# Gate stage in crossed 64x64 blocks, the router's product from unscaled images, and the third norm's squares on ScalarE

## The chip, the cores and the metric

The kernel runs as one program on all 8 cores of one Trainium2 chip. Every core works through all 32 images up to the recurrent stage (the mixing runs over the batch), and then finishes its own 4 images. The cores exchange nothing. The metric is device time in microseconds of the slowest core. Engines are called TensorE (PE in the profile), VectorE (DVE), ScalarE (ACT), GpSimd (POOL) and SyncE (SP), whose queue issues the transfers.

## The reference, cut to what matters

```python
h = patches @ W.T + b + pos                       # 32 images, 1024 tokens + 1 class token, 64 channels
# L0 attention (its scan is cancelled by a group norm with groups of one element):
g = layernorm(h) @ wg
h = h + (gn_bias * silu(g)) @ wo + bias
# L0 ffn, "mixture of depths": 511 of 1025 tokens of each image pass the MLP
x = layernorm(h)
weights = x @ wr + br                             # the router: one number for each token
sel_idx = top_k(weights, 512)[:511]
y = gelu(x[sel] @ w1 + b1) @ w2 + b2              # 64 -> 256 -> 64
h = h + x.at[sel].set(y * weights[sel])  (+ x where not selected)
# L1: a tanh recurrence over the 32 images on layernorm(h), then attention and a
# mixture of 8 experts on the core's own images
```

With a group of one channel the group norm gives its bias alone, so the scan drops out and the gate stage is what the two lines with `g` say.

## The kernel before, in words

**Layout.** An image is a tile of 128 partitions by 514 columns: partitions 0 to 63 hold the 64 channels of one half of its tokens, 64 to 127 those of the other half, and the columns are two pieces (`q` = 0, 1) of 257. `HC` holds the 32 images with their channel mean taken out, `R` the 4 own images as they are, `XN` the scaled (normed) images. PSUM is four tiles `S[0]` to `S[3]` of two banks each (`front_ps` in the profile).

**Norms.** There are three in this part (`n` = 0, 1, 2), each a chain over groups of 16 images: squares of the images (`sq`, four buffers, so the squares of four images wait for the `sums` of the four before), `sums` on TensorE into `S[3]`, `take` (a copy) and `root` (Ln, Exp with a table load) on ScalarE, `cut3` on VectorE (four instructions that split the inverse deviation in three bfloat16 parts), `spread_it` on TensorE (spreads an image's row over the 128 partitions), and `scale` on VectorE (image times spread row, into `XN`). The squares are on ScalarE for norm 0, on GpSimd for the first 28 images of norms 1 and 2 (`square_early`, line 237; `LATE` says from which image on it is ScalarE, line 231).

**Stages of the front phase**, in order of time on the profiled core:

- Embedding, up to about 66 us. TensorE multiplies the patches, VectorE adds the positions.
- Gate stage, about 68 to 150 us, 32 images. For image `r` TensorE issues: the product with `wg` into `S[0]`, once the SiLU of image `r-1` has read `S[0]`; the spread of image `r+11` into `S[2]`; the product with `wo` of image `r-1` into `S[1]`, once VectorE has added image `r-2` from `S[1]` to the stream (`add_y`, line 707). `wg` and `wo` are 128x128 matrices with the 64x64 weight twice on the diagonal (`diag2`), so one image takes two matmuls of 257 columns in each product (four in the profile, as float32 goes in two). In images 2 to 5 a `centre_own` product and its copy on ScalarE come in, and from image 7 on a `sums` every fourth image. At image 2 and at image 26 (`ROOT_AT`) VectorE does a `cut3`; the second waits for two table loads and `root` on ScalarE.
- Router stage, about 150 to 183 us. TensorE issues the spreads of norm 1 for all images, and, six images behind (`WLAG`), the router's product from pairs of normed images in `XN` (line 474, accumulated in `S[3]`). VectorE scales; GpSimd adds `XN` to the stream (line 673), image by image as it is scaled.
- Selection and MLP, about 183 to 339 us. For each image TensorE does four `widen` (64 to 256 channels, `S[0]` and `S[1]` in turn) and four `narrow` of the image before (into `S[2]`), all in 64x64 blocks; ScalarE does four GELUs (line 623) and a copy with bias (line 633), which ends the image before; so the copy in MLP image 1 is that of image 0, and there are 33 turns, 0 to 32. Meanwhile VectorE finds the 511th largest weight by bisection over the 31 bits, 34 steps in all. Each step needs a count over partitions from TensorE (`top_total`, line 350), which is written into TensorE's order at every third or fourth place, an image having eight, from place 4 on (`TOP_AT` = 4). When it is done, the selected weights go to DRAM and come back spread over partitions (SyncE's queue), and VectorE multiplies and adds (`weigh`, `end`, lines 793 and 799), which lets GpSimd square the images of norm 2; their `sums` stand behind MLP images 23 to 31 (`SUM_AT`), and the four `centre_own` in image 21 (`CENTRE_AT`).
- Recurrence, about 340 to 400 us, and the back phase (attention and experts of the own images) to the end. The change does not touch them.

Everything is an order written out by hand for each engine, with semaphores between.

## Time and profile before

| | |
|---|---|
| time, median of 3 runs | 833.19 us (828.82 to 839.98) |
| profiled execution, own time | 832.26 us |
| its span on the slowest core (core 4) | 830.5 us |
| spans of the other cores | 811.7 to 829.1 us |
| TensorE busy, share of the span | 729.2 us, 88% |
| VectorE, ScalarE, GpSimd busy | 66%, 47%, 22% |
| mean granted clock of TensorE, core 4 | 0.911 of 2.4 GHz |

TensorE's share is that of a pipelined engine whose matmul ends are modelled: 88% does not say that it never waits. The other 1.8 us of the execution lie around the span. All times in the rows below are of core 4, in microseconds from the start of the span.

### The profile page before, as it was taken

The page shows a single profiled execution, that of the slowest core. Times are in us where ns is not written, and L with a number is a line of the kernel's source. Part 1 is how long each engine was busy: PE and PEld are TensorE (multiplying, and loading weights), DVE is VectorE, ACT ScalarE, POOL GpSimd, SP SyncE. Part 2 cuts the span into 40 slices and gives each one's busy share as a digit, 9 for nine tenths or more (in the row PEclk, how much of TensorE's full clock was granted, in tenths as well). Part 3 has the DMA queues.
Part 4 walks back from the last instruction along what each step waited for, and adds up shares of the span by engine and source line. Part 5 has one row for each costly group of instructions (what it writes and reads, how often), then busy time and mean ns, then how long its engine had stood idle before and what let it go on. Part 6 is the DMA issues. An engine that isn't in the chain of part 4 may idle for free. (4 is left out here: it accounts for less than half of the span.)

```text
span 830.5 us, 19595 instructions; the slowest of 8 cores (811.7 to 830.5 us)
## 1 busy us (share of the span) xinstructions
PE 729.2 (88%) x8128; PEld 425.8 (51%) x8128; DVE 548.7 (66%) x1029; ACT 392.2 (47%) x657; POOL 181.2 (22%) x154
## 2 busy tenths in 40 slices
PE   5988998796999999699686699898989879998998
PEld 4755775344665545264454444444444335555554
DVE  1575654766553983364367788788873558998886
ACT  2444224314777766577543145455445644333332
POOL 0001434792000375000415711121113210000000
PEclk9999999898999998688776599999997879999999
DMA  7530000000002540000416504040000000000000
GB/s 190 140 99 1 1 1 1 1 1 2 2 3 83 171 139 27 1 3 2 121 73 116 104 2 60 1 59 1 1 2 2 1 1 3 2 15 15 3 15 14
DMA packets 18536, 30.68 MB, mean 37 GB/s; under 512 B 5678, under 2 KB 7728, under 8 KB 18320
## 3 DMA queue, kind: packets, MB, share of 16 engines
q1 hardware_dynamic: 17872, 28.37, 14.0%
q8 instruction: 65, 1.06, 0.5%
q10 hardware_dynamic: 576, 1.05, 0.3%
q14 instruction: 23, 0.19, 0.1%
HBM read 25.80 MB, written 3.55 MB: 35 GB/s over the span
## 5 line engine op out<-in xcount | busy, mean ns | idle before, releaser
L1597 DVE TENSOR_REDUCE mx<-pair 114x1 f32<-114x456 f32 (+3 forms) x188 | 108.1, 606 | 24.8 <-PE pair L1439 12.5
L1578 ACT ACTIVATE prob<-pair 128x684 f32<-128x684 f32 (+5 forms) x144 | 82.2, 596 | 82.6 <-PE pair L1488 59.1
L623 ACT ACTIVATE gelu_out<-front_ps,b 128x514 f32<-128x514 f32 x128 | 84.9, 691 | 74.5 <-PE front_ps L485 45.9
L237 POOL TENSOR_TENSOR sq<-HC 128x514 f32<-128x514 f32 x56 | 64.7, 1180 | 219.8 <-ACT HC L334 167.7
L1718 PE MATMUL pair<-HN,ex_w 64*64 64x257 f32 x1408 | 99.5, 396 | 0.5 <-ACT sq L1804 0.5
L1804 ACT ACTIVATE sq<-pair 128x514 f32<-128x514 f32 x88 | 52.8, 600 | 93.2 <-PE pair L1718 93.2
L1436 PE MATMUL pair<-k_stack,q_stack 96*114 96x456 bf16 (+3 forms) x240 | 75.8, 352 | 12.6 <-DVE mx L1597 7.1
L485 PE MATMUL front_ps<-XN,w 64*64 64x257 f32 x1024 | 82.6, 400 | 0.7 <-ACT gelu_out L623 0.7
L1835 DVE TENSOR_TENSOR ex_hu<-sq,pair 128x514 f32<-128x514 f32 x88 | 60.5, 688 | 13.6 <-PE pair L1718 8.6
L1718 PEld LDWEIGHTS pair<-HN,ex_w 64*64 64x64 f32 x1408 | 47.1, 135 | 43.0 <-DVE ex_hu L1835 29.3
L501 PE MATMUL front_ps<-gelu_out,w2c 64*64 64x257 f32 x896 | 68.6, 394 | 0.2
L1485 PE MATMUL pair<-q_stack,k_stack 98*128 98x342 bf16 (+8 forms) x288 | 61.6, 287 | 5.2 <-ACT prob L1578 2.6
L1847 DVE TENSOR_TENSOR ex_hu<-ex_hu,pair 128x514 f32<-128x514 f32 x88 | 60.8, 691 | 6.0 <-PE pair L1718 3.2
L1737 PE MATMUL pair<-ex_hu,ex_w 64*64 64x257 f32 x704 | 54.7, 380 | 5.6 <-DVE ex_out L1824 5.4
L1436 PEld LDWEIGHTS pair<-k_stack,q_stack 96*114 96x114 bf16 x240 | 32.3, 139 | 50.7 <-DVE mx L1597 38.1
L322 DVE TENSOR_TENSOR XN<-HC,front_ps 128x514 f32<-128x514 f32 x64 | 42.3, 686 | 24.2 <-PE front_ps L97 24.2
L485 PEld LDWEIGHTS front_ps<-XN,w 64*64 64x64 f32 x1024 | 36.4, 136 | 25.5 <-ACT gelu_out L623 16.7
L1502 PE MATMUL pair<-prob,v 128*32 128x342 f32 (+8 forms) x576 | 49.5, 417 | 0.0
L1696 POOL TENSOR_TENSOR lden<-two,lden 128x342 f32<-128x342 f32 x12 | 11.0, 913 | 158.9 <-DVE lden L1661 158.9
L530 PE MATMUL front_ps<-XN,w_ih 64*64 64x257 f32 x256 | 42.5, 457 | 1.0 <-DVE XN L319 0.8
L501 PEld LDWEIGHTS front_ps<-gelu_out,w2c 64*64 64x64 f32 x896 | 32.8, 135 | 19.2 <-ACT XN L633 6.4
L539 PE MATMUL front_ps<-XN,w_hh 64*64 64x257 f32 x248 | 40.8, 448 | 1.2 <-ACT XN L654 1.1
(224 smaller groups left out, 1307.1 us busy)
## 6 DMA issues: line engine op xcount, KB each, us to landing
gelu_out<-in_patches SPq DMA_DIRECT2D x16, 393.5 KB
silu_sel_hid<-sel_rows SPq DMA_DIRECT2D x32, 128.5 KB, 3.2
sel<-sel_rows SPq DMA_DIRECT2D x32, 128.5 KB, 3.3
q_stack<-parts_d SPq DMA_DIRECT2D x24, 128.5 KB, 4.2
parts_d<-part SPq DMA_DIRECT2D x12, 192.8 KB, 6.0
k_stack<-parts_d SPq DMA_DIRECT2D x24, 64.2 KB, 4.5
ex_w<-in_ex_w SPq DMA_DIRECT2D x2, 704.0 KB, 7.5
out<-ex_out ACTq DMA_DIRECT2D x4, 257.0 KB, 2.6
```

What stands on the lines that cost most here:

```text
L237: nc.gpsimd.tensor_tensor(sq[r % NSQ][:], HC[:, r, :, :], HC[:, r, :, :], op=ALU.mult).then_inc(squared[n], 1)
L485: last = nc.tensor.matmul(S[n % 2][rows(z), h, 0:CH], w1[rows(h), 128 * m + 64 * z:128 * m + 64 * z + 64], XN[rows(h), i, q, :], start=Tru ...
L501: last = nc.tensor.matmul(S[2][rows(h), q, 0:CH], (w2 if own(x) else w2c)[rows(z), m, :], gelu_out[rows(z), x % 2, m, q, h, :], start=turn ...
L623: nc.scalar.activation(gelu_out[:, i % 2, m, q, :, :], S[(4 * i + k) % 2][:, :, 0:CH], ACT.Gelu_apprx_tanh, bias=b1[:, m:m + 1]).then_inc( ...
L1436: last = nc.tensor.matmul(to, Q[g][0:HD * NT, h, TB * t:TB * t + TB], K[g][0:HD * NT, h // 2, s:s + w], start=True, stop=not edge)
L1485: last = nc.tensor.matmul(slot[0:m, z, 0:w], K[i % 3][:, kv, SB * s:SB * s + m], Q[i % 3][:, 2 * kv + z, t0:t0 + w], start=True, stop=not ...
L1578: nc.scalar.activation(prob[(u // 2) % 3][0:m, 2 * kv:2 * kv + 2, 0:w], ps[n % 2][0:m, :, 0:w], ACT.Exp, scale=0.25).then_inc(expd, 1)
L1597: nc.vector.tensor_reduce(out, places[(NU * x + n) % len(places)][0:TB, 0:nh * w].rearrange("p (h n) -> p h n", h=nh), axis=AX.X, op=ALU.m ...
L1718: last = nc.tensor.matmul(out[64 * c:64 * c + 64, h, 0:CH], w[64 * h:64 * h + k, 128 * t + 64 * c:128 * t + 64 * c + 64], x[64 * h:64 * h ...
L1737: last = nc.tensor.matmul(yp[64 * h:64 * h + 64, q, 0:CH], w2[64 * z:64 * z + 64, t, :], hu[2 * (tile % 3) + q][64 * z:64 * z + 64, h, :], ...
L1835: nc.vector.tensor_tensor(buf[:], sl[n % 2][:], up[:, :, 0:CH], ALU.mult).then_inc(gated, 1)
L1847: nc.vector.tensor_tensor(buf[:], buf[:], wp[:, :, 0:CH], ALU.mult).then_inc(weighted, 1)
```

## The change

1. **Gate stage.** `wg`, `wo`, `woc` and `woT` become 128x64 (the weight stacked twice). Each product is four matmuls of 64x64 blocks: for piece `q` and half `h`, rows `h` of the array and output partitions `h^q`. So the two halves of piece 1 are swapped in the SiLU tile, and the second product swaps them back. The spreads of images 11 to 31 in this stage take 64x64 blocks too.
2. **Router.** The product is taken from `HC`, before the scaling, at set places among the spreads (`PAIRS_AT`), and the inverse deviations of the images are brought to the same rows by one product with a selection matrix `own_row` (`router_root`). VectorE copies that from PSUM, multiplies and adds the bias, where before it only added the bias. GpSimd's adds change `HC` in place, so each waits until the product has read its pair (`w_pairs`). The first `widen` waits for the last scales, where before the router's tail stood between.
3. **Selection.** The sign is applied by a `tensor_tensor` with a broadcast operand, where before it was a `tensor_scalar` (line 762). `TOP_AT` goes from 4 to 8, so the first count stands at place 8 of the MLP's order instead of place 4.
4. **Third norm.** The squares of images 0 to 27 go from GpSimd to ScalarE, placed behind the GELUs of MLP images 21 to 31 (`SQUARE_AT`, up to four in an image). `CENTRE_AT` goes from 21 to 20, and the `sums` to images 21, 23, 25, 27, 29, 30, 31.

```diff
-TOP_AT = 4
-CENTRE_AT = 21
-SUM_AT = [23, 25, 26, 27, 28, 30, 31]
+TOP_AT = 8
+CENTRE_AT = 20
+SUM_AT = [21, 23, 25, 27, 29, 30, 31]
+SQUARE_AT = {21: (0, 1, 2, 3), 22: (4, 5), 23: (6, 7), 24: (8, 9, 10), 25: (11,), 26: (12, 13, 14), 27: (15,), 28: (16, 17),
+             29: (18, 19), 30: (20, 21, 22, 23), 31: (24, 25, 26, 27)}
+PAIRS_AT = {4: 2, 7: 2, 9: 4, 12: 2, 15: 2, 18: 2, 21: 2}
+ROW_ROOT_AT = 9
...
-            if n < 2:
+            if n == 1 or m < B - LAG + AHEAD:
                 mm2(nc, slot, pick[:, r % GROUP, :], thirds[r // GROUP]).then_inc(spread[n], 1)
                 return
...
+                def gate(r):
+
+                    for q in range(2):
+                        for h in range(2):
+                            last = nc.tensor.matmul(S[0][rows(h ^ q), q, 0:CH], wg[rows(h), :], XN[rows(h), r, q, :],
+                                                    start=True, stop=True)
+                    last.then_inc(g_ready, 1)
+
+                def gated_out(r):
+
+                    for q in range(2):
+                        for h in range(2):
+                            last = nc.tensor.matmul(S[1][rows(h), q, 0:CH], (wo if own(r) else woc)[rows(h ^ q), :],
+                                                    silu[r % 2][rows(h ^ q), q, :], start=True, stop=True)
+                    last.then_inc(y_ready, 1)
...
-                        mm2(nc, S[0], wg[:], XN[:, r, :, :]).then_inc(g_ready, 1)
+                        gate(r)
...
-                        mm2(nc, S[1], (wo if own(r - 1) else woc)[:], silu[(r - 1) % 2]).then_inc(y_ready, 1)
+                        gated_out(r - 1)
...
+                def router_pair(j):
+
+                    for q in range(2):
+                        at = 31 - 16 * (1 - q) - j
+                        for z in range(2):
+                            last = nc.tensor.matmul(S[3][rows(z), 0, 0:CH], wr[:, at:at + 64], HC[:, 2 * j + z, q, :],
+                                                    start=j == 0 and q == 0, stop=j == B // 2 - 1 and q == 1)
+                    last.then_inc(w_pairs, 1)
+
+                def router_root():
+
+                    pe.wait_ge(rs_done[1], 2)
+                    for g in range(2):
+                        for q in range(2):
+                            at = 24 - 8 * g - 16 * (1 - q)
+                            last = nc.tensor.matmul(S[3][:, 1, 0:CH], own_row[:, at:at + 128], rs[g][:, q, :],
+                                                    start=g == 0 and q == 0, stop=g == 1 and q == 1)
+                    last.then_inc(w_rooted, 1)
+
+                pe.wait_ge(copied[1], BO)
+                j = 0
+                for i in range(B):
+                    spread_it(pe, i, 1, i)
                     if i == 2:
                         sums(pe, B // TILES_ - 1, 1)
...
+                    for _ in range(PAIRS_AT.get(i, 0)):
+                        if j == 0:
+                            pe.wait_ge(in3, 16 * len(third))
                             pe.wait_ge(var_taken[1], 2)
...
+                        router_pair(j)
+                        j += 1
+                    if i == ROW_ROOT_AT:
+                        router_root()
...
+                    if n < 2:
+                        pe.wait_ge(normed[1], B - 1 + n)
...
+                            if k < len(SQUARE_AT.get(i, ())):
+                                square(act, SQUARE_AT[i][k], 2)
...
                     pool.wait_ge(normed[1], i + 1)
+                    pool.wait_ge(w_pairs, i // 2 + 1)
                     nc.gpsimd.tensor_tensor(stream(i), stream(i), XN[:, i, :, :], op=ALU.add).then_inc(x_added, 1)
 
-                for r in range(LATE[2]):
-                    square_early(pool, r, 2)
...
-                dve.wait_ge(w_summed, 1)
-                then(v.tensor_scalar(wts[:], S[3][:, 0, 0:CH], br[:, 0:1], None, ALU.add))
+                dve.wait_ge(w_pairs, B // 2)
+                dve.wait_ge(w_rooted, 1)
+                then(v.tensor_copy(u, S[3][:, 1, 0:CH]))
+                then(v.tensor_tensor(wts[:], S[3][:, 0, 0:CH], u, ALU.mult))
+                then(v.tensor_tensor(wts[:], wts[:], br[:].broadcast_to([128, CH]), ALU.add))
...
-                then(v.tensor_scalar(u, wts[:], sgn[:, 0:1], None, ALU.mult))
+                then(v.tensor_tensor(u, wts[:], sgn[:].broadcast_to([128, CH]), ALU.mult))
```

## Rows read from the trace of the kernel before

**Rows 1.** Timeline of TensorE, gate stage (start, us, engine, line, operation)

```profile
95.14 1.11 PE L97 MATMUL front_ps<-silu_sel_hid,woc 128*128 128x257 f32 x4
96.09 1.03 PE L97 MATMUL front_ps<-XN,wg 128*128 128x257 f32 x4
96.96 0.38 PE L97 MATMUL front_ps<-rstd_thirds,pick 128*128 128x257 bf16 x2
97.19 1.11 PE L97 MATMUL front_ps<-silu_sel_hid,woc 128*128 128x257 f32 x4
```

**Rows 2.** Timeline of VectorE, gate stage: adds of images 2, 7, 19, 25, 26, 31

```profile
79.29 0.75 DVE L707 SCALAR_TENSOR_TENSOR R<-front_ps,attn_b,R 128x514 f32<-128x514 f32 x1
...
92.20 0.75 DVE L707 SCALAR_TENSOR_TENSOR HC<-front_ps,attn_bc,HC 128x514 f32<-128x514 f32 x1 [0.18 <-PE front_ps L97]
...
120.10 0.75 DVE L707 SCALAR_TENSOR_TENSOR HC<-front_ps,attn_bc,HC 128x514 f32<-128x514 f32 x1 [0.18 <-PE front_ps L97]
...
133.27 0.75 DVE L707 SCALAR_TENSOR_TENSOR HC<-front_ps,attn_bc,HC 128x514 f32<-128x514 f32 x1 [1.29 <-PE front_ps L97]
...
139.16 0.74 DVE L707 SCALAR_TENSOR_TENSOR HC<-front_ps,attn_bc,HC 128x514 f32<-128x514 f32 x1
...
149.41 0.75 DVE L707 SCALAR_TENSOR_TENSOR HC<-front_ps,attn_bc,HC 128x514 f32<-128x514 f32 x1 [1.33 <-PE front_ps L97]
```

**Rows 3.** Timeline of ScalarE, gate stage, one SiLU

```profile
97.16 0.60 ACT L595 ACTIVATE silu_sel_hid<-front_ps 128x514 f32<-128x514 f32 x1 [1.45 <-PE front_ps L97]
```

**Rows 4.** Timeline of TensorE, products in 64x64 blocks of the MLP

```profile
268.32 0.66 PE L485 MATMUL front_ps<-XN,w 64*64 64x257 f32 x8
268.80 1.05 PE L501 MATMUL front_ps<-gelu_out,w2c 64*64 64x257 f32 x16
```

**Rows 5.** Windows: us, busy of PE, PEld, DVE, ACT, POOL, then granted clock, DMA, GB/s

```profile
136.00:150.00 14.00, 10.51 (x60) 6.78 (x52) 7.44 (x9) 5.17 (x9) 4.31 (x4) 1.00 0.01 2
...
154.00:161.00 7.00, 2.88 (x23) 1.33 (x22) 6.89 (x8) 1.35 (x2) 7.00 (x5) 0.86 0.00 0
161.00:166.00 5.00, 4.99 (x22) 2.04 (x24) 3.53 (x6) 0.00 (x0) 5.00 (x5) 0.51 0.01 3
```

**Rows 6.** Timeline of TensorE, end of the router's product

```profile
179.56 3.69 PE L474 MATMUL front_ps<-XN,wr 128*64 128x257 f32 x32
```

**Rows 7.** Timeline of VectorE, first scales of the router stage, start of the selection

```profile
150.65 4.29 DVE L322 TENSOR_TENSOR XN<-HC,front_ps 128x514 f32<-128x514 f32 x7
...
183.30 0.49 DVE L755 TENSOR_SCALAR token_w<-front_ps,br 128x257 f32<-128x257 f32 x1 [2.57 <-PE front_ps L474]
...
185.95 6.38 DVE L762 TENSOR_SCALAR rstd<-token_w,top_sgn 128x257 f32<-128x257 f32 x1
```

**Rows 8.** Timeline of GpSimd, adds of the images

```profile
156.56 35.62 POOL L673 TENSOR_TENSOR HC<-HC,XN 128x514 f32<-128x514 f32 x28
```

**Rows 9.** Timeline of ScalarE, MLP: copies in images 1, 19, 20, 21, 32, GELUs, late squares

```profile
198.62 0.68 ACT L633 ACTIVATE XN<-front_ps,b 128x514 f32<-128x514 f32 x1
...
270.94 0.68 ACT L633 ACTIVATE XN<-front_ps,b2c 128x514 f32<-128x514 f32 x1
...
274.87 0.68 ACT L633 ACTIVATE XN<-front_ps,b2c 128x514 f32<-128x514 f32 x1
...
283.32 0.69 ACT L633 ACTIVATE XN<-front_ps,b2c 128x514 f32<-128x514 f32 x1
...
287.84 1.27 ACT L623 ACTIVATE gelu_out<-front_ps,b 128x514 f32<-128x514 f32 x2
...
338.33 0.69 ACT L633 ACTIVATE XN<-front_ps,b2c 128x514 f32<-128x514 f32 x1 [3.81 <-PE front_ps L501]
...
341.53 2.18 ACT L231 ACTIVATE sq<-HC 128x514 f32<-128x514 f32 x4
```

**Rows 10.** Timeline of TensorE, the third of the seven sums of norm 2

```profile
306.45 1.08 PE L252 MATMUL front_ps<-sq,average 128*32 128x257 f32 x16 [1.91 <-POOL sq L237]
```

**Rows 11.** Timeline of VectorE, an end beside a square of GpSimd

```profile
293.69 1.53 DVE L799 TENSOR_TENSOR HC<-HC,XN 128x514 f32<-128x514 f32 x1
```

More of the change, by code:

```diff
@@ L151, in front_phase @@
         tokb = P.sb(c, "tokb", [128, 1])
-        wg, wo, woc, woT = (P.sb(c, n, [128, 128]) for n in ("wg", "wo", "woc", "woT"))
+        wg, wo, woc, woT = (P.sb(c, n, [128, D]) for n in ("wg", "wo", "woc", "woT"))
         gnb, ab, abc = (P.sb(c, n, [128, 1]) for n in ("gnb", "attn_b", "attn_bc"))
@@ L160, in front_phase @@
         wr, br = P.sb(c, "wr", [128, 95]), P.sb(c, "br", [128, 1])
+        own_row = P.sb(c, "own_row", [128, 152])
         average = P.sb(c, "average6", [128, TILES_, 32])
@@ L170, in front_phase @@
                   (w2T[:], A["w2T"]), (b2[:], A["b2"])]
-        third = [(w1[:], A["w1"]), (w2[:].rearrange("p m d -> p (m d)"), A["w2"]), (b1[:], A["b1"]), (wr[:], A["wr"]), (br[:], A["br"]),
+        third = [(w1[:], A["w1"]), (w2[:].rearrange("p m d -> p (m d)"), A["w2"]), (b1[:], A["b1"]), (wr[:], A["wr"]), (br[:], A["br"]), (own_row[:], A["own_row"]),
                  (same[:], A["same"]), (before[:], A["before"]), (w_x[:], A["w_ih"]), (w_h[:], A["w_hh"]),
@@ L401, in later_products @@
                     pe.wait_ge(in2, 16 * len(second))
-                    nc.tensor.matmul(S[2][:, 0, 0:128], woT[:], centre, start=True, stop=True)
+                    for h in range(2):
+                        nc.tensor.matmul(S[2][rows(h), 0, 0:D], woT[rows(h), :], centre[rows(h), rows(h)], start=True, stop=True)
                     for m in range(2):
@@ L460, in _ @@
                 pe.wait_ge(y_added, B)
-                for i in range(B + WLAG):
-                    if i < B:
-                        spread_it(pe, i, 1, i)
+                def router_pair(j):
[5 more added lines that the diff above has]
+                    last.then_inc(w_pairs, 1)
@@ L470, in _ @@
                             pe.wait_ge(var_taken[1], 2)
-                        for q in range(2):
-                            at = 31 - 16 * (1 - q) - x // 2
-                            for z in range(2):
-                                last = nc.tensor.matmul(S[3][rows(z), 0, 0:CH], wr[:, at:at + 64], XN[:, x - 1 + z, q, :],
-                                                        start=x == 1 and q == 0, stop=x == B - 1 and q == 1)
-                last.then_inc(w_summed, 1)
+                        router_pair(j)
@@ L1913, in layouts @@
     r["tokb"] = col(f["L0_tok_b"])
-    r["wg"], r["wo"], r["woT"] = diag2(f["L0_attn_wg"]), diag2(f["L0_attn_wo"]), diag2(f["L0_attn_wo"].T)
+    r["wg"], r["wo"], r["woT"] = (np.tile(w, (2, 1)) for w in (f["L0_attn_wg"], f["L0_attn_wo"], f["L0_attn_wo"].T))
     r["gnb"], r["attn_b"] = col(f["L0_attn_gn_bias"]), col(f["L0_attn_bias"])
@@ L1974, in tables @@
     r["pick"] = z.reshape(128, GROUP * 128)
+    row, z = p[p % 8 < 2], np.zeros((128, 152), np.float32)
+    z[row, 24 + 64 * (row // 32 % 2) + 32 * (row % 8) + 2 * (row % 32 // 8) + row // 64] = 1.0
+    r["own_row"] = z
     image, order = 2 * (p % 16) + p // 64, p // 16 % 4 ^ 1
```

15 lines of the change are left out of this document (7 added, 8 removed).

## The prediction, as it was made

> **What bounds the kernel now.** I read the span and clocks of the cores, then the timeline of each engine through the front phase, since the change ends where the recurrence begins; what comes later counts as unchanged.
>
> *Gate stage.* TensorE goes round without a gap: from one `wo` product to the next are 2.05 us, made of 0.95 for that product, 0.87 for the `wg` product and 0.23 for the spread [rows 1]. A second loop is just as long: `wo` product 1.11, VectorE's add 0.75 from the same PSUM tile [rows 2], and 0.19 of handing over make 2.05 too. So cutting TensorE's work helps only as far as this loop shrinks with it. The stage runs from the add of image 2 at 79.29 to that of image 31 at 149.41. Twelve images take 27.90 (7 to 19): 9.30 for four, hence 4 x 2.05 and 1.10 for one `sums`. Between images 25 and 26 stand 5.89, in which ScalarE takes the root and VectorE cuts it [rows 2].
>
> *Router stage.* VectorE scales an image in 0.61 [rows 7], but TensorE has, beside two spreads, a router's pair of some 0.92 [rows 6], so TensorE sets the pace, and four pairs are still left behind the last spread [rows 6]. The weights are read at 183.30 [rows 7]. In the middle TensorE was 2.88 us busy in 7, and then had half its clock (0.51, the 1.2 GHz level) while it was wholly busy for 5 us [rows 5].
>
> *Start of the MLP.* The sign product at 185.95 took 6.38 for 257 columns [rows 7]; it ended at 192.33, and GpSimd's unbroken row of adds at 156.56 + 35.62 = 192.18 [rows 8]. TensorE's second count stands behind it in order, and with it the MLP: the copy in MLP image 1 comes at 198.62 [rows 9].
>
> *End of the MLP.* A plain image is 3.93 (270.94 to 274.87), bounded by TensorE. From 270.94 to the last copy at 338.33 are 67.39 for 13 turns [rows 9], of which 51.1 are plain time, 4.5 the four centre products (the third turn, 8.45), and the rest seven `sums` and waits like the 1.91 for GpSimd's squares [rows 10].
>
> **The change, part by part.**
>
> *1. Gate stage.* Where four blocks of 64x64 cover the array, a product of the same 514 columns starts 0.48 behind the one before and lasts 0.66 [rows 4]. I price the gate products like that; crossed as they are, each uses all four blocks. TensorE's turn becomes 0.48 + 0.23 + 0.48 = 1.19. The loop over `S[1]` becomes 0.66 + 0.75 + 0.19 = 1.60, that over `S[0]` 0.66 + 0.60 of SiLU [rows 3] + 0.19 = 1.45. So the add loop sets 1.60, not TensorE. In a turn with `sums` TensorE needs 0.48 + 1.02 + 0.48 + 0.23 = 2.2 without being covered whole; I take 2.1, so four images 6.9 for 9.30. Sum: images 7 to 19 save 3 x 2.4 = 7.1; 19 to 25 (13.17, one `sums`) become 5 x 1.6 + 1.9 = 9.9, saving 3.2; 25 to 26 saves nothing, as ScalarE's root and VectorE's cut follow each other there; 26 to 31 (10.25) become 8.0, saving 2.2; 2 to 7 (12.91) have three turns with a centre product of 0.87, about 2.07 each, a plain one and one with `sums`, 9.9, saving 3.0; filling the stage saves 1.2 (two `wg` and one `wo` product). Together **17**. GpSimd's squares keep up: four in some 4.1 and a `sums` of 1.1 are under 6.9 (estimate from 1.0 each; its adds, the nearest rows, are 1.27 [rows 8]). Bounds: no gain if the blocks went one after another; 24 if only TensorE counted (28 turns at 0.86). Kept as 8 and 20.
>
> *2. Router.* TensorE: 22 spreads (5 to 6), `sums` 1.0, 16 pairs at 0.92 to 1.0, the root product 1.7 (four matmuls of 128x128 at 0.43, half of 0.87 [rows 1]): 24 in all. The pairs no longer hang on scales, so they fill the cut that left it idle, and the slow clock there goes. From 150.2, the end of the last add (149.41 + 0.75) [rows 2], that gives 174.5 for the last pair; then ten spreads go at VectorE's 0.61, so the last scale ends at 181. Against 183.3 that is 2 earlier. VectorE's start of the selection has two operations more, 0.9. GpSimd's adds start when the second image pair is read, and 32 at 1.27 end near 196 instead of 192.
>
> *3. The stall.* The sign product is now a `tensor_tensor`. The nearest row for one with two SBUF inputs beside GpSimd is 1.53, of twice the columns [rows 11]: it waited for one GpSimd instruction, not for the row of them. So I price it, and the bias sum, at 0.43 + 0.9 each. The sign product then costs 1.3 instead of 6.4. MLP turn 0 takes 3.4 (four GELUs behind four `widen`), turn 1 4.0, with some 0.7 of waiting at the first two counts, which the shift to place 8 covers for the most part: the copy in turn 1 comes at 181.3 + 0.6 + 3.4 + 4.0 = 189.3, for 198.62 [rows 9]. Parts 2 and 3 together save **9.3**. Bounds 0 and 11.
> The trace gives no such wait for the sign product's new form directly. The Trainium skill, SBUF — State Buffer, § Who interferes with whom, says that a VectorE instruction with two SBUF inputs contends with a GpSimd instruction that reads SBUF, just as a two-port `tensor_scalar` does, and that the loser is blocked fully. By it the new form is not free of the wait; whether it waits for one add or for all is the second rival.
>
> The half image by which the last count is later (four places, 2.0) moves the selected weights: they were back 17 us behind the end of the selection for four own images; the centre products of turn 20 then have 2 us to spare (estimate from the same timeline), so I cost it at nothing; without this cover it costs what it is late.
>
> *4. Third norm.* Four GELUs and a copy come 0.58 apart (two in 1.27), so 2.9 us of ScalarE in 3.93 [rows 9]; a square adds 0.54 (four in 2.18) [rows 9]. Counted by turn, those with one square stay with TensorE (3.9, with `sums` 4.8 to 4.9), with two 4.0, with three 4.5. In turns 21, 30 and 31 four squares stand before a `sums` of the same turn: TensorE waits for the last square, then does `sums` and a `widen` before ScalarE can go on: 4 x 0.58 + 4 x 0.54 + 1.0 + 0.66 + handing over = 6.3. From 270.94 on: centre turn 8.45; 6.3; 4.0; 4.9; 4.5; 4.8; 4.5; 4.8; 4.6; 4.9; 6.3; 7.9 (turn 31 and the last `narrow`): 66.0, and 0.6 since a turn's first GELU stands 0.58 behind the copy, 66.6 for 67.39. So I take **0** for this part: it trades waits for GpSimd for waits for ScalarE. Bounds -3 and +10 (each square 0.3 dearer, as by a handing over).
>
> *5. Loads* of weights are smaller by as much as `own_row` adds: nothing, they hide behind the embedding's patches, and without that cover would be under 0.5.
>
> Sum: 832.3 - 17 - 9.3 - 0 = **806**, against the profiled execution. The median of the runs, 833.2, is 0.9 above it, so nothing is added.
>
> **The rivals.**
>
> *A. As forecast*, 799 to 813. Chance 0.63.
>
> *B. The sign product still waits for the whole row of GpSimd's adds.* For it: the old one ended with that row to 0.15 us [rows 7, 8], the new has two SBUF inputs, and the row now ends near 196. Against it: the 1.53 [rows 11]. It would stand from 185 to 196; the copy of turn 1 comes at some 201, so part 2 and 3 lose 2 instead of saving 9.3: 817. Chance 0.10.
>
> *C. The gate products don't overlap as in the MLP*, or a handing over comes in between, since here each group stands alone behind a wait. For it: the turn rests on latencies, which I took from one row; against it: the MLP's groups of eight [rows 4]. At 1.85 a turn, 8 instead of 17: 815. Chance 0.11.
>
> *D. ScalarE sets the end of the MLP.* Each square costs 0.85 instead of 0.54: 28 x 0.3 = 8, so 814. Against it: four followed in 2.18 [rows 9]. Chance 0.12.
>
> *E. Slower: TensorE loses its clock.* Its work per turn falls from 2.04 in 2.05 to 1.19 in 1.60, and in the last ten spreads of the router stage to 0.23 in 0.61. The trace shows it at the 1.2 GHz level after 2.88 busy in 7 [rows 5]. At that level a turn is 2 x 1.19 = 2.4, and 31 turns with seven `sums` of 2.0 would make the stage some 15 longer instead of 17 shorter; pairs and spreads doubled make the router stage 52 instead of 33; less the 6 of the stall the whole is near 860. It decides from a turn in which the granted clock falls under about 0.75 on average. Against it: 10.51 busy in 14 kept 1.00 [rows 5], and the new turn is 0.66 + 0.66 + 0.38 of busy time in 1.60. Chance 0.04. A short fall only at the start of the MLP costs 1 to 2 and lies in A.
> The Trainium skill, TensorE: Matmul & The Clock Gate, § What's actually happening, has the clock follow how busy the array has been; by it a leaner stage risks its clock. The trace agrees for the idle stretch of the router stage alone (0.51).
>
> **How the numbers follow.** The likeliest is A: 806. The range takes in A, B, C and D and leaves out E and the tails: 798 to 819. What a measurement of this kernel can tell from no change is about 2%, 16.7 us, so faster means under 816.5: A and D whole, most of C, under half of B: 0.86. Within 2%: the rest of B and C and a part of E: 0.11. Slower: 0.03.
>
> **What would show it.** Gate stage: adds 1.6 apart and 6.9 for four images, granted clock 1.00; at 2.0 the blocks don't overlap. Router: last pair near 158 (17 earlier than 174.5), widen near 164. Sign product under 1.5 us and GpSimd's row ending near 179; if it is 8 to 10 us, B. Copy of turn 1 about 26 before 198.62. From the copy of turn 19 to the last: 64 to 69; over 73 is D. Then the recurrence about 26 earlier, with the rest unchanged. The forecast is wrong if the gate loop has a wait that I didn't see, or if the end of the MLP waits for VectorE's `end` of images that the squares now need earlier.

## The result and the profile after

The kernel after took 821.12 us (median of 4 runs, 818.17 to 825.27), the kernel before 831.28 beside it: ratio 0.9893, 95% interval 0.985 to 0.9935. Timed again on another chip it was 820.9 against 828.76, ratio 0.989 (0.9856 to 0.9925). So the change gains 1.1%: both intervals exclude no gain at all, but it is inside the 2% that count as no change here; forecast were 806 us and 3.2%, with a range of 798 to 819.

Where the time went, by stage, as medians over the eight cores of the profiled execution. Each stage is the distance between two instructions that both kernels have: the add of image 0 and of image 31 in the gate stage, ScalarE's copy in MLP turns 1, 19 and 32, VectorE's last add to `R`, and the end. In some executions the cores of one die have a lower granted clock and are longer; where a trace below is of such an execution, the other die's cores are called undisturbed.

| us | before | after | change | forecast |
|---|---|---|---|---|
| start to add of image 0 | 70.6 | 71.0 | +0.4 | -1.2 |
| gate stage, add 0 to add 31 | 76.6 | 64.1 | -12.5 | -15.8 |
| add 31 to copy of turn 1 (router, start of selection) | 49.2 | 52.4 | +3.1 | -9.3 |
| copy of turn 1 to copy of turn 19 | 72.3 | 72.3 | 0 | 0 |
| copy of turn 19 to the last | 65.5 | 66.4 | +0.9 | 0 |
| recurrence | 56.9 | 57.8 | +0.9 | 0 |
| the rest | 429.7 | 430.1 | +0.4 | 0 |
| span, median of cores | 821.7 | 814.9 | -6.8 | -26.3 |

The time is that of the slowest core. It stood 8.8 above the median core before (core 4, 830.5) and 3.2 after (core 6, 818.1). Before, half of that was the recurrence, 61.2 on core 4 for 56.9 on the median core, with 2.3 in the start and 1.9 in the end of the MLP, at a granted clock of 0.911; after, it was the rest, 433.4 for 430.1. The change touches neither the recurrence nor the rest. Between the medians of the runs the gain is 10.2, and 7.9 on the other chip.

The page of the kernel after: its first line, busy time, and the granted clock in 40 slices.

```profile
span 818.1 us, 20204 instructions; the slowest of 8 cores (808.2 to 818.1 us)
PE 694.5 (85%) x8414; PEld 388.7 (48%) x8414; DVE 543.2 (66%) x1031; ACT 402.7 (49%) x685; POOL 147.1 (18%) x126
PEclk9999998969999999899896599999999989999999
```

TensorE is 35 us less busy than before (729.2), but that sets two cores of different clock side by side; on the median core it is 694 for 712, so 18 less, and the span fell by 6.8: most of that work was no bound. GpSimd's 18% for 22% are the 28 squares it lost.

**The gate stage** does what was forecast, in kind. VectorE's timeline, core 6 (start, us, operation), adds of images 11 to 15:

```profile
94.70 0.75 DVE L751 SCALAR_TENSOR_TENSOR HC<-front_ps,attn_bc,HC 128x514 f32<-128x514 f32 x1
96.32 0.75 DVE L751 SCALAR_TENSOR_TENSOR HC<-front_ps,attn_bc,HC 128x514 f32<-128x514 f32 x1
97.94 0.75 DVE L751 SCALAR_TENSOR_TENSOR HC<-front_ps,attn_bc,HC 128x514 f32<-128x514 f32 x1 [0.23 <-PE front_ps L430]
99.57 0.75 DVE L751 SCALAR_TENSOR_TENSOR HC<-front_ps,attn_bc,HC 128x514 f32<-128x514 f32 x1 [0.27 <-PE front_ps L430]
101.99 0.75 DVE L751 SCALAR_TENSOR_TENSOR HC<-front_ps,attn_bc,HC 128x514 f32<-128x514 f32 x1
```

Plain turns are 1.62 (forecast 1.60; 2.05 in [rows 2]), the turn with `sums` is 2.42 (2.1), four images 7.29 (6.9; 9.30 before). The 0.66 that a group of eight products takes in the MLP [rows 4] holds here too. Three rows of the windows of that core answer to [rows 5]: us, busy of PE, PEld, DVE, ACT, POOL, granted clock, DMA, GB/s.

```profile
120.00:126.00 6.00, 2.43 (x36) 0.89 (x32) 4.15 (x6) 4.33 (x6) 2.52 (x2) 0.93 0.02 4
126.00:132.00 6.00, 5.20 (x44) 2.53 (x48) 1.98 (x4) 1.20 (x2) 2.08 (x2) 0.50 0.00 0
...
146.00:160.00 14.00, 14.00 (x112) 8.63 (x108) 11.07 (x17) 0.00 (x0) 14.00 (x12) 1.00 0.01 1
```

Behind the root at image 26, in which TensorE was 2.43 busy in 6, the clock is at the 1.2 GHz level (0.50) and three turns take 2.1 each instead of 1.62. In the router stage, where the kernel before showed 0.51 [rows 5], the clock is now 1.00.

**The wait moved.** The scales and the start of the selection on VectorE, core 6:

```profile
160.57 6.09 DVE L329 TENSOR_TENSOR XN<-HC,front_ps 128x514 f32<-128x514 f32 x10 [0.78 <-PE front_ps L97]
166.58 0.42 DVE L800 COPY rstd<-front_ps 128x257 f32<-128x257 f32 x1
167.03 0.43 DVE L801 TENSOR_TENSOR token_w<-front_ps,rstd 128x257 f32<-128x257 f32 x1
167.49 13.67 DVE L802 TENSOR_TENSOR token_w<-token_w,br 128x257 f32<-128x257 f32 x1
...
182.79 0.42 DVE L809 TENSOR_TENSOR rstd<-token_w,top_sgn 128x257 f32<-128x257 f32 x1
```

Beside it GpSimd adds images. Its timeline, then the waits of TensorE in the same stretch (who waited for whom, us in total, times, longest), then ScalarE's copy of turn 1, all of core 6:

```profile
145.74 35.14 POOL L719 TENSOR_TENSOR HC<-HC,XN 128x514 f32<-128x514 f32 x28
```

```profile
PE front_ps L357 <- DVE rstd L804: 11.2, 1, 11.2
```

```profile
187.91 0.68 ACT L678 ACTIVATE XN<-front_ps,b 128x514 f32<-128x514 f32 x1
```

The router stage itself is as forecast: scales end at 166.66, 31.4 behind the last add at 135.22, where 31 were forecast (150.2 to 181). The sign product (L809) takes 0.42, under the 1.5 that was to be the sign of success. But the bias sum (L802), a `tensor_tensor` too now, takes 13.67, from 167.49 to 181.16, and GpSimd's row ends at 145.74 + 35.14 = 180.88. It is the wait of [rows 7, 8], at an earlier instruction and twice as long, since VectorE now comes 13.4 us before the row's end and not 6.2. On all eight cores it is 13.67 to 13.70. The waits show what hangs on it: TensorE's first count, in order ahead of the MLP's products, stands 11.2 us, and the copy of turn 1 comes at 187.91.

### The profile page after: what moved, and what is told of

It reads as the page before. It is cut to its first block and busy times, and to the rows that moved or that the text cites. A ratio compares the mean times of both kernels' runs of the same rounds, so it can differ in the third digit from the quotient of the medians.

```text
span 818.1 us, 20204 instructions; the slowest of 8 cores (808.2 to 818.1 us)
## 1 busy us (share of the span) xinstructions
PE 694.5 (85%) x8414; PEld 388.7 (48%) x8414; DVE 543.2 (66%) x1031; ACT 402.7 (49%) x685; POOL 147.1 (18%) x126
## 5 line engine op out<-in xcount | busy, mean ns | idle before, releaser
L1483 PE MATMUL pair<-k_stack,q_stack 96*114 96x456 bf16 (+3 forms) x240 | 76.6, 357 | 14.3 <-DVE mx L1644 6.9
L544 PE MATMUL front_ps<-gelu_out,w2c 64*64 64x257 f32 x896 | 66.5, 384 | 0.2
L1532 PE MATMUL pair<-q_stack,k_stack 98*128 98x342 bf16 (+8 forms) x288 | 61.2, 284 | 5.9 <-ACT prob L1625 3.1
L236 ACT ACTIVATE sq<-HC 128x514 f32<-128x514 f32 x68 | 40.2, 628 | 26.1 <-PE front_ps L259 25.4
L242 POOL TENSOR_TENSOR sq<-HC 128x514 f32<-128x514 f32 x28 | 29.0, 1061 | 100.2 <-ACT HC L341 79.0
L1356 POOL MEMSET k_stack<- 2x2056 bf16 x3 | 5.4, 1806 | 207.4 <-POOLq L70 207.2
L1532 PEld LDWEIGHTS pair<-q_stack,k_stack 98*128 98x128 bf16 (+1 forms) x288 | 27.2, 104 | 25.7 <-ACT prob L1625 9.7
```

The costliest lines, as they stand in the source:

```text
L544: last = nc.tensor.matmul(S[2][rows(h), q, 0:CH], (w2 if own(x) else w2c)[rows(z), m, :], gelu_out[rows(z), x % 2, m, q, h, :], start=turn ...
L1483: last = nc.tensor.matmul(to, Q[g][0:HD * NT, h, TB * t:TB * t + TB], K[g][0:HD * NT, h // 2, s:s + w], start=True, stop=not edge)
L1532: last = nc.tensor.matmul(slot[0:m, z, 0:w], K[i % 3][:, kv, SB * s:SB * s + m], Q[i % 3][:, 2 * kv + z, t0:t0 + w], start=True, stop=not ...
```

## The experiments

Where a time stands without a ratio, the kernel ran once, and the reading rests on the trace.

**1. Take the second SBUF tensor away from the bias sum and the sign product.** A `tensor_scalar` that also writes an accumulator does the same with one tensor from SBUF and one value for each partition.

```
-then(v.tensor_tensor(wts[:], wts[:], br[:].broadcast_to([128, CH]), ALU.add))
+then(v.tensor_scalar(wts[:], wts[:], br[:, 0:1], None, ALU.add, ALU.add, accum_out=count[:]))
-then(v.tensor_tensor(u, wts[:], sgn[:].broadcast_to([128, CH]), ALU.mult))
+then(v.tensor_scalar(u, wts[:], sgn[:, 0:1], None, ALU.mult, ALU.add, accum_out=count[:]))
```

> The changed kernel with the bias sum and the sign product as tensor_scalar that also writes its accumulator. In the changed kernel the bias sum took 13.67 us and ended 0.3 after GpSimd's unbroken row of adds. Theory (the instruction waits for that whole row because it needs the path to SBUF that VectorE shares with GpSimd, and this form does not need it: line 757 of the kernel before took 0.42 beside the same row): both take under 0.6 us, the copy of MLP turn 1 comes 10 to 12 us earlier, the kernel takes about 810 us. Rival 1 (the weights are late for another reason, the wait only shows up there): the wait of about 13 us moves to the next instruction, no gain. Rival 2 (the gain is eaten at the end of the MLP, where the squares need VectorE's ends): under 4 us of gain.

828.4 against 842.46, ratio 0.9826 (0.9745 to 0.9906). The two instructions take 0.48 and 0.47, and the copy of turn 1 comes 13.0 us earlier (39.4 behind the last add). But ten of these are given back: on the undisturbed cores turns 1 to 19 take 81.7 to 82.3 instead of 72.3, all of it in the first of them. VectorE, core 4, the first two updates of the selection loop, which reads `kept` and `found` from SBUF:

```profile
174.68 7.71 DVE L818 SCALAR_TENSOR_TENSOR top_cand<-top_kept,top_found 128x1 int32<-128x1 int32 x1
...
183.78 0.16 DVE L818 SCALAR_TENSOR_TENSOR top_cand<-top_kept,top_found 128x1 int32<-128x1 int32 x1
```

One element for each partition, 7.71 us, up to the end of the row. The next instruction with two SBUF inputs took the wait over, and by then the MLP stood behind the loop's counts: on this core TensorE waits 7.4 us for the count's input. The same edit of the sign product alone in the kernel before:

> The kernel before with only its sign product (6.38 us) in the form that also writes the accumulator. Theory: 0.5 us, the MLP starts 6 us earlier and the kernel gains 6 to 8 us (about 0.992). Rival (the wait is hidden, as the end of the MLP waits for GpSimd's squares, which hang on the selection): under 2 us. Sets what the stall alone was worth before the change.

835.87 against 842.46, 0.9887 (0.9831 to 0.9943); the sign product takes 0.47 for 6.38, and the loop's first update, core 6, takes 4.23 and ends with the row, at 189.39 (GpSimd's last six adds below):

```profile
185.16 4.23 DVE L771 SCALAR_TENSOR_TENSOR top_cand<-top_kept,top_found 128x1 int32<-128x1 int32 x1
```

```profile
181.96 7.41 POOL L673 TENSOR_TENSOR HC<-HC,XN 128x514 f32<-128x514 f32 x6
```

The copy of turn 1 is only 2.1 earlier. The medians lie 6.6 apart; what the rest of that comes from, the stages don't show.

**2. Is it size, or the broadcast operand?** Two sums of SBUF tensors, 514 and then 257 columns, no broadcast, stand ahead of the selection.

> The changed kernel with two sums of two SBUF inputs added on VectorE just before the weights are read, the first of 514 columns, the second of 257, neither with a broadcast operand; their results go to a buffer that nobody reads. The forecast took 1.53 us for such a sum beside GpSimd. Theory a (any such instruction waits for the row once it is unbroken): the first takes about 13 us and all after it are short. Theory b (a small or odd number of columns is what makes it wait): the first takes 1.5, the second about 12. Theory c (the broadcast operand is what makes it wait): both take 0.7 to 1.6 and the bias sum 11.

822.46. VectorE, core 6:

```profile
167.80 14.89 DVE L800 TENSOR_TENSOR sq<-sq 128x514 f32<-128x514 f32 x1
182.73 0.43 DVE L801 TENSOR_TENSOR sq<-sq 128x257 f32<-128x257 f32 x1
...
184.12 0.43 DVE L804 TENSOR_TENSOR token_w<-token_w,br 128x257 f32<-128x257 f32 x1
```

The first sum took the whole wait. The second and the bias sum (L804) took none, but the row had ended by then, so of size they show nothing; that comes from the instructions that did meet the row: 514 columns here (14.89), 257 with a broadcast operand in the kernel after (13.67), one in experiment 1 (7.71). So the first instruction of this kind waits, whatever its size, and nothing in the bias sum itself matters.

**3. Break the row.** In the first kernel GpSimd pauses at image 21 until the sign product is done; in the second it waits behind each add for its own semaphore.

```
 pool.wait_ge(w_pairs, i // 2 + 1)
+if i == 21:
+    pool.wait_ge(top, 9)
```

> The changed kernel, its VectorE instructions as they are, but GpSimd's row of adds pauses before image 21 until the sign product is done. Theory (the row holds VectorE off): the bias sum takes 0.43 to 1.6 us, the sign product 0.43, and the start of the MLP is as early as with the other form; the row then ends about 3 to 5 us later. Rival (the form with a broadcast operand is slow by itself): the bias sum stays at 13 us.

810.01, copy of turn 1 at 39.3, bias sum and sign product 0.43; but GpSimd stood still while these two ran (its adds end at 165.52 on core 6 and go on at 170.01), so they met no add at all. Behind the pause the row lasts 13.6 more, and now each L820 of the loop waits for one add and no longer. VectorE, core 6, the bias sum and two of the updates:

```profile
165.62 0.43 DVE L804 TENSOR_TENSOR token_w<-token_w,br 128x257 f32<-128x257 f32 x1
...
173.83 1.17 DVE L820 SCALAR_TENSOR_TENSOR top_cand<-top_kept,top_found 128x1 int32<-128x1 int32 x1
...
176.29 1.17 DVE L820 SCALAR_TENSOR_TENSOR top_cand<-top_kept,top_found 128x1 int32<-128x1 int32 x1
```

Five such waits put turns 1 to 19 at 76.0 (72.3). The other form:

> The kernel after, where GpSimd waits behind each of its 32 adds in the router's stage for that add's own semaphore, so that the row has a gap behind each instruction. Theories L and S alike (it is the unbroken row that shuts VectorE out): the bias sum takes 0.4 to 1.6 us instead of 13.7; each two-input instruction of the selection loop that meets the row waits for one add, about 1.1 us, as behind the pause. Copy of turn 1 some 12 us earlier, turns 1 to 19 in 74 to 77 us, 806 to 814 us in all. Rival (the lock goes by the number of adds still queued, not by gaps): the bias sum still takes over 10 us, 820 us.

811.54. Adds are 1.36 apart instead of 1.23, the bias sum waits 0.4 at most beside them, copy of turn 1 at 40.0, turns 1 to 19 in 74.1. Core 6:

```profile
174.37 0.79 DVE L803 TENSOR_TENSOR token_w<-token_w,br 128x257 f32<-128x257 f32 x1
```

No long wait was seen here without an unbroken row. The row alone is not enough for one: the 11 adds behind the pause were unbroken too.

**4. No second SBUF input anywhere.** As in 1, and both updates of the loop as `tensor_scalar` with `found` as a scalar for each partition:

```
-v.scalar_tensor_tensor(cand[:], kept[:], 1 << (BITS - 2 - n), found[:], ALU.bitwise_or, ALU.bitwise_or)
+v.tensor_scalar(cand[:], kept[:], 1 << (BITS - 2 - n), found[:, 0:1], ALU.bitwise_or, ALU.bitwise_or)
-then(v.tensor_tensor(found[:], kept[:], found[:], ALU.bitwise_or))
+then(v.tensor_scalar(found[:], kept[:], found[:, 0:1], None, ALU.bitwise_or))
```

> The kernel after, with every instruction of VectorE between the router's sum and the last step of the selection loop written so that it reads at most one operand from SBUF as a tensor: bias sum, sign product (both with an accumulator that is thrown away), and in the loop L818 and L821, which take found as a per-partition scalar. Theory 1, the wait hangs on two tensor operands from SBUF: none of these waits, copy of turn 1 some 13 us earlier than in the kernel after (39.4 us behind the last add of the gate stage instead of 52.4), the MLP's turns 1 to 19 in 72 to 73 us (82.3 where only the bias sum and the sign product were rewritten, 72.3 in the kernel after), so 802 to 806 us, ratio to before about 0.967. Theory 2, any instruction of VectorE that reads and writes SBUF in fp32 or int32 waits once the row of GpSimd is long: some other instruction takes 5 to 13 us in the stretch from 168 to 182 us and the time stays at 813 to 822.

808.87 (807.46 to 809.84) against 841.05, ratio 0.9617 (0.9584 to 0.965). VectorE and GpSimd, core 6:

```profile
167.47 0.48 DVE L802 TENSOR_SCALAR_CACHE_REDUCE token_w<-token_w,br 128x257 f32<-128x257 f32 x1
...
171.10 0.47 DVE L809 TENSOR_SCALAR_CACHE_REDUCE rstd<-token_w,top_sgn 128x257 f32<-128x257 f32 x1
...
173.19 0.21 DVE L818 TENSOR_SCALAR top_cand<-top_kept,top_found 128x1 int32<-128x1 int32 x1
```

```profile
145.71 35.25 POOL L719 TENSOR_TENSOR HC<-HC,XN 128x514 f32<-128x514 f32 x28
```

No wait is left beside a row of the same length, up to 180.96: copy of turn 1 at 39.4, turns 1 to 19 in 72.8. The Trainium skill, SBUF — State Buffer, § Who interferes with whom, says that a VectorE instruction with at most one SBUF input outside the two-port modes doesn't contend with GpSimd, and that the `tensor_scalar` that also writes out its accumulator can't enter such a mode. By that rule, the trace agrees: 0.48 with the accumulator, 6.38 without it [rows 7], beside the same kind of row. The loop's updates have no accumulator and don't wait either (0.21, one element for each partition); so the form without it waited at 257 columns of float32, and not at 128x1.

The same rewriting (sign product and loop) in the kernel before:

> The kernel before, where sign product and both updates of the selection loop read one SBUF tensor at most. If only the lock between VectorE and GpSimd holds the selection (sign product 6.4 us in before, and 4.1 us at the loop's L771 where the sign product alone was rewritten): 5 to 7 us less than before, copy of turn 1 some 2 us earlier and turns 1 to 19 unchanged or up to 1 us shorter in the first case only if the MLP waits for the selection. Rival (the MLP's first copy waits for GpSimd's adds and not for the selection): 0 to 2 us less.

822.65 against 828.76, 0.9915 (0.9883 to 0.9947); copy of turn 1 at 41.9 for 49.2, so 7.3 earlier, where the expectation had some 2. The wait was worth 6 to 7 us before, all of it on the path, as the forecast of part 3 had it.

**5. What each part is worth.** First the kernel after once more, then part 1 alone on the kernel before, then part 1 and the rewritten selection with the old router and third norm, and the kernel of experiment 4 again. The first two ran on one chip (before 828.76), the last two on another (829.5).

> The kernel after, unchanged, timed on the chip of the next three, so that it can be set against them and against before by rounds. 0.985 to 0.993 of before if the ratio first measured holds.

> The kernel before with part 1 alone: the gate's products and the late spreads in 64x64 blocks and the weights as 128x64 tensors; router, selection and third norm as before. If the gate stage of the kernel after shows what part 1 is worth (from the first add to the last 64.1 us instead of 76.6): 12 to 13 us less than before, ratio 0.985. The stage from the last add to the copy of turn 1 stays at 47 to 50 us. Rival (the gate stage is slow or fast only together with the new router stage, whose work begins under its end): under 9 us or over 15 us.

> The kernel before with part 1 (gate stage) and the selection rewritten as in the kernel above, but router and third norm as before. Copy of turn 1 at 42.2 us behind the last add (49.5 less the 7.3 that the rewriting gave in the kernel before), end of the MLP 65.2 as with part 1 alone: 6 to 7 us under part 1 alone, so 811, ratio 0.978. If the router's new form gains, as forecast, 2 to 3 us, the kernel above is faster by that less the 1.2 us that its end of the MLP costs: 1 to 2 us apart. Rival (router part worth nothing or less): this one is as fast or faster.

> The kernel after with one tensor operand from SBUF at most in every VectorE instruction of the selection's loop and head, again, beside the next kernel on one chip. If the wait for GpSimd's row is all that the forecast missed behind the gate stage: copy of turn 1 at 39.4 us behind the last add (forecast for the kernel after 39.9 = 49.2 less 9.3), and 12 to 13 us less than the kernel after, so a ratio of 0.973 to 0.976 where before is near 829 us. If 0.962 again, before and not this kernel is what differs from chip to chip.

| kernel | us | ratio to before | 95% | gate | 31 to copy 1 | turns 1 to 19 | end of MLP |
|---|---|---|---|---|---|---|---|
| after | 820.9 | 0.989 | 0.9856 to 0.9925 | 64.4 | 52.6 | 72.4 | 66.8 |
| part 1 alone | 817.63 | 0.9866 | 0.9834 to 0.9897 | 64.6 | 49.5 | 72.3 | 65.2 |
| part 1, selection rewritten | 812.89 | 0.9784 | 0.9721 to 0.9847 | 64.0 | 41.4 | 72.8 | 65.3 |
| after, selection rewritten | 809.88 | 0.9751 | 0.9703 to 0.9799 | 64.1 | 39.4 | 72.8 | 66.4 |

Part 1 alone has a lower median than the whole change: by the medians parts 2 to 4 as built cost 3.3 us, though the intervals overlap; the two stages that differ give +3.1 and +1.6. With the wait gone, the new router is worth 2.0 between the last add and the copy of turn 1, which is the 2 of the forecast, and the end of the MLP costs 1.1; of the totals the intervals overlap. The last kernel beats the kernels before and after; on the chip of experiment 4 the same code had 808.87 and a ratio of 0.9617, because there the kernel before took 841 instead of 829.

The third norm's squares back on GpSimd, with the old turns of its sums, in the kernel after:

> The kernel after, with the third norm's squares back on GpSimd (28) and ScalarE (4) and the sums at the old turns. If part 4 is worth nothing, as forecast (66.6 against 65.5 to 67.4 us from the copy of turn 19 to the last): 818 to 822 us, that stretch 65 to 68 us. If moving the squares to ScalarE costs: the stretch under 65 and the whole 1 to 3 us less than the kernel after. If it gains: over 68 and the whole over 823.

820.9; from the copy of turn 19 to the last 66.6 for 66.4, with waits for GpSimd's squares ahead of four `sums`, like [rows 10]; TensorE, core 6, the longest of them:

```profile
296.80 1.08 PE L257 MATMUL front_ps<-sq,average 128*32 128x257 f32 x16 [2.07 <-POOL sq L242]
```

So part 4 alone is worth nothing, as forecast. The rest of the distance to 65.3 must then come with the new router or the later places of the counts (`TOP_AT`); these weren't tried apart, and the cause isn't shown.

**6. When does a request wait for one add, and when for all?** A sum of two SBUF tensors, 128x1, goes behind single scales of the router stage, beside the row: five of them (images 12, 16, 20, 24, 28), one (20), one (24), two (20, 27). Times into the row count from GpSimd's first add to `HC`; its adds to `R`, some 5.6 us, stand before it without a gap. A request is an instruction of VectorE with two tensors from SBUF.

```
 scale(dve, i, 1, i)
+if i >= 12 and i % 4 == 0:
+    nc.vector.tensor_tensor(sq[1][:, 0, 0:1], sq[2][:, 0, 0:1], sq[3][:, 0, 0:1], ALU.add)
```

> The kernel after, with a 128x1 sum of two SBUF tensors on VectorE behind the scales of images 12, 16, 20, 24 and 28 of the router's stage, beside the row of GpSimd's adds. Theory L (a wait becomes long only where VectorE has asked for nothing of this kind for many of GpSimd's instructions): each probe takes under 1.5 us, the bias sum then under 1.6 us, the copy of turn 1 comes 40 to 46 us behind the last add of the gate stage instead of 52.4, and the whole takes 808 to 815 us. Theory S (an instruction that finds GpSimd's next adds all ready waits until the row is empty, whenever it comes): the first probe takes 10 us or more, the later scales wait behind it, and the time is 820 us or more.

827.09, two cores being late from a slower clock. On seven cores all five took 0.15 to 1.35, the bias sum 1.33 and the copy of turn 1 came at 41.6 on the undisturbed ones: theory L (the wait is long only after a long quiet), it seemed. But on core 6 the fourth took 9.92, 2.3 us behind the end of the third:

```profile
157.32 0.92 DVE L774 TENSOR_TENSOR sq<-sq 128x1 f32<-128x1 f32 x1
...
160.58 9.92 DVE L774 TENSOR_TENSOR sq<-sq 128x1 f32<-128x1 f32 x1
```

```profile
143.95 26.53 POOL L719 TENSOR_TENSOR HC<-HC,XN 128x514 f32<-128x514 f32 x21
171.18 1.27 POOL L719 TENSOR_TENSOR HC<-HC,XN 128x514 f32<-128x514 f32 x1 [0.70 <-DVE XN L329]
```

It ended at 170.50, when GpSimd had no scaled image left (143.95 + 26.53 = 170.48) and waited for the scales that stood behind this very instruction.

> The kernel after with one 128x1 sum of two SBUF tensors on VectorE, behind the scale of image 20 of the router's stage, some 12 us into GpSimd's row and some 11 us behind VectorE's last instruction that met it (cut3, 1.65 us). Theory L (long quiet, then shut out until the row breaks): the probe takes about 10 us, until GpSimd has added every image that was scaled, on all cores; the later bias sum waits for at most 1.4 us. Theory P (whether it waits for one add or for all hangs on where in an add it arrives): under 1.5 us on most cores, then 10 us or more at the bias sum.

820.85. After 11 us without a request, 13.4 us into the row, the probe waited for one add on every core; the bias sum, 7.5 us later, for all the rest, 13.65 to 13.71. Core 4:

```profile
159.36 0.92 DVE L774 TENSOR_TENSOR sq<-sq 128x1 f32<-128x1 f32 x1
167.74 13.71 DVE L804 TENSOR_TENSOR token_w<-token_w,br 128x257 f32<-128x257 f32 x1
```

Theory L falls: a quiet of 11 us gave a short wait, one of 7.5 us the long one. The outcome is the one that theory P named, so the phase within an add was left. Against it stand the other kernels: adds begin 1.23 apart, and requests 0.13 into one (the bias sum), 0.45 (experiment 2), 0.9 to 1.1 and on one core 0.39 (experiment 1) were all shut out, this probe 0.38 into one was not.

> The kernel after with a single 128x1 sum of two SBUF tensors behind the scale of image 24, some 16 us into GpSimd's row. The one behind image 20, 13.4 us into it, waited for one add (0.9 us, all cores), a request 20.8 us into it for the rest of the row. Theory T (from some 14 to 20 us into the row on, every request is shut out unless one came in the last 4 us): 8 us or more, ended by GpSimd running out of scaled images. Theory R (where VectorE still scales images, a request waits for one add; shut out only when scaling is over): 0.4 to 1.4 us, and 13.7 us at the bias sum.

819.75. Every core asked 16.63 to 16.65 us into the row. Four waited 9.90 to 9.92, four 1.33 to 1.35 and then 12.4 at the bias sum. Cores 0 and 2:

```profile
165.00 9.92 DVE L774 TENSOR_TENSOR sq<-sq 128x1 f32<-128x1 f32 x1
```

```profile
158.88 1.33 DVE L774 TENSOR_TENSOR sq<-sq 128x1 f32<-128x1 f32 x1
165.25 12.44 DVE L804 TENSOR_TENSOR token_w<-token_w,br 128x257 f32<-128x257 f32 x1
```

> The same with two such sums, behind the scales of images 20 and 27, so that no more than 4.3 us lie between one request and the next up to the bias sum. Theory T with recent requests keeping the row fair: both under 1.4 us and the bias sum under 1.8 us, copy of turn 1 at 40 to 43 us behind the last add. Theory T without it: the second takes 5 us or more. Theory R: both under 1.4 us and the bias sum 13 us again.

821.96. The first sum was short on all cores (0.88 to 0.92). The second was 0.75 to 0.79 on six and 11.8 on two; of the six, five then had a short bias sum (0.73) and one 12.99. The second sum on cores 0 and 1:

```profile
161.45 0.76 DVE L774 TENSOR_TENSOR sq<-sq 128x1 f32<-128x1 f32 x1
```

```profile
162.34 11.76 DVE L774 TENSOR_TENSOR sq<-sq 128x1 f32<-128x1 f32 x1
```

Neither theory T nor R is borne out whole, and theory P has no room for two outcomes at one phase: place in the row and a recent request shift the odds, and at the same moment one core waits for one add and its neighbour for all.

## Why the forecast was wrong, step by step

**The step that failed is number 3, the price of a two-input instruction beside GpSimd's row.** It was put at 0.43 + 0.9 for the bias sum and the sign product, from the 1.53 of [rows 11], "it waited for one GpSimd instruction, not for the row of them". The bias sum cost 13.67. The 1.53 was read rightly, but it came from another meeting. There VectorE's two-input instructions followed each other without a pause, and the two engines took turns: three of them took 1.53 each, and GpSimd's squares, some 1.04 long elsewhere, 1.49 each, in a row of four without a gap. GpSimd, core 4 of the kernel before:

```profile
292.17 5.40 POOL L237 TENSOR_TENSOR sq<-HC 128x514 f32<-128x514 f32 x4 [7.22 <-PE front_ps L252]
```

The bias sum came 21.8 us into a row of adds, 19.7 us after VectorE's last request. Which of these differences (squares or adds, four or 32 of them, requests close together or far apart) makes the price isn't shown. The row that was nearest in kind of neighbour was [rows 7, 8]: the same GpSimd adds, the same place in the program, a wait to the end. I had put that off to another form of instruction. Experiments 1 and 2 show that size and broadcast operand don't matter, experiment 3 that breaks in the row end it, experiment 4 that it is this wait and no other: with it gone the copy of turn 1 comes at 39.4, where the forecast's own sum gives 49.2 - 9.3 = 39.9.

**Rival B** had the mechanism, at 0.10 and at the wrong instruction: it looked at the sign product and placed the wait from 185 to 196. The bias sum stands before it, and the faster router stage brought it further from the row's end, so that the gain of the router turned into wait one for one. B's row end was right as well: 196 forecast, and 45.7 behind the last add measured, which is 195.1 on the same scale. That the row's end sets the start (here 180.88, then 7.0 to the copy of turn 1) is why the stage is 3.1 longer and not shorter, B's "lose 2".

**Part 1** was sized 17 and gave 12.1 (with the start). Against the forecast's own pieces, core 6: images 7 to 19 save 6.0 for 7.1, since the turn with `sums` is 2.42 and not 2.1; 19 to 25 3.0 for 3.2; 25 to 26 lose 0.4, as two of `cut3`'s four instructions run 1.41 and 1.15 beside GpSimd's squares; 26 to 31 save 0.7 for 2.2, of which 1.4 is the slow clock; 2 to 7 save 2.5 for 3.0; filling the stage saved nothing that shows for 1.2 (the start differs by up to 7 us between cores). Images 0 to 2, which the forecast left out, save 0.4. In the turn with `sums` TensorE has 0.48 + 1.0 + 0.48 + 0.23 and is not free of gaps between them: the forecast had that sum, 2.2, and then took less. Rival C did not come: plain turns are 1.62, not 1.85.

**Rival E** is there in small. The clock fell behind the root, where TensorE is idle, and cost 1.4; in the steady turns it was 1.00. The Trainium skill, TensorE: Matmul & The Clock Gate, § What's actually happening, has the clock follow how busy the array has been; the row of 126 to 132 us agrees.

**Part 2** came as forecast: last pair at 158.25 + 1.96, scales over 31.4 behind the last add, 2.0 gained once the wait is gone.

**Part 4** came as forecast in sum, 66.4 for 66.6: the centre turn is 8.45, turns with four squares 4.95 to 6.3. Rival D did not come; a square and a GELU together take ScalarE 1.09, less than the 0.58 + 0.54 that was reckoned. Beside the median core of before (65.5) it is 0.9 more.

**The recurrence** was forecast as unchanged. It is 56.9 in the kernel before and 57.0 with its whole selection rewritten, 57.6 to 59.5 in the kernels with part 1, but also 58.1 in the kernel before with the sign product alone rewritten (medians over cores). So part 1 isn't shown to be the reason, and why stays open.

In sum, by stage, for the median core: the stage with the wait missed its forecast by 12.4, part 1 by 4.9, end of the MLP, recurrence and rest by 2.2, together 19.5. Less the 5.6 by which the slowest core stood nearer to the median core, and with 1.2 by which the runs' median lies above the profiled execution, that is the 15 between 806 and 821. The 5.6 is luck: nothing in the change explains it, and without it the miss would have been some 21. With the wait gone 809.9 was measured, inside the range, and 4 above the forecast, by which part 1 had fallen short.

## What to carry to other kernels

Before pricing a VectorE instruction with two SBUF tensors, or a wide float32 `tensor_scalar` without accumulator, look at what GpSimd does at that moment: beside a row of ready adds its price can be the row's end, whatever its size, and a short price seen beside another row doesn't rule that out. When such a wait is found, rewrite every instruction of the kind up to the row's end at once, or it moves to the next (L762 to L771, L802 to L818); where that can't be, give GpSimd a semaphore wait. And name the observation that would show the wait gone as the time at which the next engine starts, not as the duration of one instruction: the sign product was short, as foretold, and the wait was there.

## What the runs showed of the hardware

- A VectorE instruction of one element for each partition stood 7.71 us, and one of 257 columns 13.67, through six to eleven GpSimd adds that began 1.23 apart; the adds themselves were not slowed.
- Whether it waits for one add or for all that are ready isn't settled by its own timing: 16.63 to 16.65 us into the row, in one execution, four cores waited 9.9 and four 1.34. Up to 13.6 us all requests were short, from 20.8 us on, with no request in the 5 us before, all were long, in every kernel with an unbroken row. What decides stays open.
- A request soon after a short one was short on most cores, not on all: 2.3 to 2.7 us behind the end of the last one, 16.6 us into the row (21.1 on two cores), 1 of 8 was long; 4.2 us behind it 2 of 8; 3.2 us behind it 1 of 6. With requests every 2.5 us in the 13.6 us row behind the pause none was.
- Beside GpSimd's squares, with VectorE's requests following each other, the engines took turns, 1.53 and 1.49 us each.
